# Output projection of each attention tile moved from behind the loop into the loop

### What is the reference?

```python
attn = jnp.einsum('bhqd,bhkd->bhqk', q, k)
attn = jax.nn.softmax(attn.astype(jnp.float32), axis=-1)
attn = _fq_unsigned(attn, axis=-1)
out = jnp.einsum('bhqk,bhkd->bhqd', attn, v)
out = jnp.transpose(out, (0, 2, 1, 3)).reshape(B, N, C)
return out @ Wp + bp
...
x = x + _L1_xattn_ref(_layernorm(x, axis=-1), ...)
x = x + _L1_ffn_ref(_layernorm(x, axis=-1), L1_ffn_weight, L1_ffn_bias)   # x @ ternary(weight).T + bias
```

### Which lines change?

Every finished tile but the last is turned, multiplied with wp and added to the residual while the next tile is in the loop. The turned tile lies in the tile's own PSUM bank, the product in the half of it that the filler transposes used; in the three steps that do this the fillers are left out. ScalarE makes two copies for it, GpSimd one addition, and the GpSimd addition of bp is made in two halves in two steps. Behind the loop the sums of seven tiles are taken with one inverse root for tiles 0 and 1 and one for tiles 2 to 6; the last tile goes through alone. The output goes in five units, and the order of every engine's list behind the loop is a new one.

```diff
+TURN_AT = 9
+COPY_AT = 10
+PROJECT_AT = 11
+MOVE_AT = 13
+ADD_AT = 15
+UNITS = ((0, 1), (2, 3), (4, 5), (6,), (7,))
 ...
-        attT = sb("attT", [P, 2, 2 * C, P])
+        attT = sb("attT", [P, 2, C, P])
+        proj = sb("proj", [P, 2, D])
         x4 = vq
 ...
-        PV_BANKS = [6, 7, 6]
+        PV_BANKS = [6, 7]
 ...
-        PRODUCT_BANKS = [0, 1, 6, 7]
+        TURN_BANKS = [4, 5, 2, 3, 4]
+        PRODUCT_BANKS = [0, 1, 0, 1, 5]
 
 ...
+            def add_projection(t):
+
+                pool.wait_ge(proj_moved, t + 1)
+                pool.wait_ge(x3b_ready, 2 * t + 2)
+                g.tensor_tensor(xs[:, t, :], proj[:, t % 2, :], xs[:, t, :], ALU.add).then_inc(x3_ready, 1)
+
             def attention(t, k):
                 for u in range(H):
                     exp_bias(t, u)
                     if not (first_tile(t) and u < UNPACK_LAG):
                         unpack(*before(t, u, UNPACK_LAG))
-                    if u == BIAS_AT:
-                        g.tensor_tensor(xs[:, t, :], xs[:, t, :], bp_b[:, :], ALU.add).then_inc(x3b_ready, 1)
+                    if u in (BIAS_AT, BIAS_AT + 1):
+                        part = slice((u - BIAS_AT) * P, (u - BIAS_AT + 1) * P)
+                        g.tensor_tensor(xs[:, t, part], xs[:, t, part], bp_b[:, part], ALU.add).then_inc(x3b_ready, 1)
+                    if u == ADD_AT and not first_tile(t):
+                        add_projection(t - 1)
 
             pool.wait_ge(ld_b, 48)
             pool.wait_ge(h3_ready, NT)
             pool.wait_ge(qinv_ready, 2)
 ...
-            def fourth_root(g2):
-                pool.wait_ge(sums4_ready, g2 + 1)
-                inverse_root(G * g2, G * g2 + G, rstd4)
-
-            def scatter_output(g2):
-
-                pool.wait_ge(x4_ready, g2 + 1)
-                for t in range(G * g2, G * g2 + G):
+            def fourth_root(i):
+                pool.wait_ge(sums4_ready, ROOTS[i][1])
+                inverse_root(*ROOTS[i], rstd4)
+
+            def scatter_output(i):
+
+                pool.wait_ge(x4_ready, i + 1)
+                for t in UNITS[i]:
                     g.indirect_dma_start(out_rows, bass.IndirectOffsetOnAxis(ap=token_of[:, t:t + 1], axis=0),
                                          x4[:, t, :], None).then_inc(stored, 16)
 
-            for u in range(H - UNPACK_LAG, H):
+            fourth_root(0)
+            for u in range(H - UNPACK_LAG, H - 2):
                 unpack(NT - 1, u)
-            for g2 in range(NG):
-                fourth_root(g2)
+            fourth_root(1)
+            for u in range(H - 2, H):
+                unpack(NT - 1, u)
             pool.wait_ge(ld_order, 16)
-            for g2 in range(NG):
-                scatter_output(g2)
+            scatter_output(0)
+            scatter_output(1)
+            fourth_root(2)
+            for i in range(2, len(UNITS)):
+                scatter_output(i)
 ...
+            def copy_att(t):
+
+                act.wait_ge(attT_full, t + 1)
+                if t >= 2:
+                    act.wait_ge(proj_full, t - 1)
+                a.copy(attT[:, t % 2, :, :].rearrange("p c q -> p (c q)"),
+                       ps[:, PV_BANKS[t % 2], 0:D]).then_inc(attT_ready, 1)
+
+            def move_projection(t):
+
+                act.wait_ge(proj_full, t + 1)
+                if t >= 2:
+                    act.wait_ge(x3_ready, t - 1)
+                a.copy(proj[:, t % 2, :], ps[:, PV_BANKS[t % 2], D:2 * D]).then_inc(proj_moved, 1)
+
             def attention(t, k):
                 for u in range(H):
                     head_exp(t, k, u)
+                    if u == COPY_AT and not first_tile(t):
+                        copy_att(t - 1)
+                    if u == MOVE_AT and not first_tile(t):
+                        move_projection(t - 1)
 
             tiles(act, attention)
 
-
-            def copy_att(g):
-                copy_group(g, attT_full, attT, TURN_BANKS[g], proj_full, attT_ready)
-
-            def copy_h4(g):
-                copy_group(g, h4T_full, hT, TURN_BANKS[g], tern_full, h4T_ready)
-
-            copy_att(0)
-            copy_att(1)
-            copy_att(2)
-            copy_att(3)
-            for g in range(NG):
-                copy_h4(g)
+            def copy_h4(i):
+
+                act.wait_ge(h4T_full, i + 1)
+                if i >= 2:
+                    act.wait_ge(tern_full, i - 1)
+                n4 = len(UNITS[i]) * C
+                a.copy(hT[:, i % 2, 0:n4, :].rearrange("p c q -> p (c q)"),
+                       ps[:, TURN_BANKS[i], 0:n4 * P]).then_inc(h4T_ready, 1)
+
+            copy_h4(0)
+            copy_h4(1)
+            copy_att(NT - 1)
+            for i in range(2, len(UNITS)):
+                copy_h4(i)
 ...
+            def add_projection(t):
+
+                dve.wait_ge(proj_full, t + 1)
+                dve.wait_ge(x3b_ready, 2 * t + 2)
+                v.tensor_tensor(xs[:, t, :], ps[:, PV_BANKS[t % 2], D:2 * D], xs[:, t, :], ALU.add).then_inc(x3_ready, 1)
 ...
             tiles(dve, attention)
-            invert_sums(NT - 1)
-
-            def fourth_norm(g):
-                dve.wait_ge(rstd4, g + 1)
-                norm_tiles(G * g, G * g + G, h4_ready)
-                step(v.tensor_tensor(x4[:, G * g:G * g + G, :], xs[:, G * g:G * g + G, :],
-                                     bt_b[:, :].unsqueeze(1).broadcast_to([P, G, D]), ALU.add))
-
-            def add_projection(g):
-                dve.wait_ge(proj_full, g + 1)
-                step(v.tensor_tensor(tokens_of(xs, g), ps[:, PRODUCT_BANKS[g], :], tokens_of(xs, g), ALU.add))
-                group_sums(g).then_inc(sums4_ready, 1)
-
-            def add_ternary(g):
-                dve.wait_ge(tern_full, g + 1)
-                v.tensor_tensor(tokens_of(x4, g), ps[:, PRODUCT_BANKS[g], :], tokens_of(x4, g), ALU.add).then_inc(x4_ready, 1)
-
-            dve.wait_ge(x3b_ready, NT)
-            add_projection(0)
-            add_projection(1)
-            divide(NT - 1, NT - 1)
+
+            def unit(a, i):
+                return a[:, UNITS[i][0]:UNITS[i][-1] + 1, :].rearrange("p t d -> p (t d)")
+
+            def fourth_sums(lo, hi):
+
+                for t in range(lo, hi):
+                    v.bn_stats(stats[:, t, :], xs[:, t, :]).then_inc(dve_done, 1)
+                n[0] += hi - lo
+                dve.wait_ge(dve_done, n[0])
+                for t in range(lo, hi):
+                    v.bn_aggr(mv[:, t, :], stats[:, t, :]).then_inc(sums4_ready, 1)
+
+            def fourth_norm(i):
+
+                dve.wait_ge(rstd4, [k for k, (lo, hi) in enumerate(ROOTS) if lo <= UNITS[i][0] < hi][0] + 1)
+                norm_tiles(UNITS[i][0], UNITS[i][-1] + 1, h4_ready)
+
+            def output_base(i):
+                step(v.tensor_tensor(x4[:, UNITS[i][0]:UNITS[i][-1] + 1, :], xs[:, UNITS[i][0]:UNITS[i][-1] + 1, :],
+                                     bt_b[:, :].unsqueeze(1).broadcast_to([P, len(UNITS[i]), D]), ALU.add))
+
+            def add_ternary(i):
+                dve.wait_ge(tern_full, i + 1)
+                v.tensor_tensor(unit(x4, i), ps[:, PRODUCT_BANKS[i], 0:len(UNITS[i]) * D], unit(x4, i), ALU.add).then_inc(x4_ready, 1)
+
+            last_tile = NT - 1
+            dve.wait_ge(x3_ready, NT - 1)
+            fourth_sums(0, 2)
+            fourth_sums(2, 4)
             fourth_norm(0)
-            add_projection(2)
+            invert_sums(last_tile)
+            fourth_sums(4, 7)
+            output_base(0)
+            output_base(1)
             fourth_norm(1)
-            add_projection(3)
+            add_ternary(0)
+            divide(last_tile, last_tile)
             fourth_norm(2)
-            add_ternary(0)
+            output_base(2)
+            add_ternary(1)
             fourth_norm(3)
-            for g in range(1, NG):
-                add_ternary(g)
+            add_projection(last_tile)
+            dve.wait_ge(x3_ready, NT)
+            fourth_sums(last_tile, NT)
+            output_base(3)
+            fourth_norm(4)
+            output_base(4)
+            for i in range(2, len(UNITS)):
+                add_ternary(i)
 ...
+                if u == 0 and t >= 2:
+                    pe.wait_ge(proj_moved, t - 1)
                 if fillers:
-                    idle = ps[:, PV_BANKS[k % NS], D:2 * D].bitcast(BF16)
+                    idle = ps[:, PV_BANKS[t % 2], D:2 * D].bitcast(BF16)
 ...
+            def att_turn(t):
+
+                pe.wait_ge(att_ready, t + 1)
+                for c in range(C):
+                    last = m.transpose(ps[:, PV_BANKS[t % 2], c * P:(c + 1) * P], att[:, t, c * P:(c + 1) * P], identf[:, :])
+                last.then_inc(attT_full, 1)
+
+            def project(t, c):
+
+                if c == 0:
+                    pe.wait_ge(attT_ready, t + 1)
+                    pe.wait_ge(scaled_wp, 1)
+                last = m.matmul(ps[:, PV_BANKS[t % 2], D:2 * D], attT[:, t % 2, c, :], wp_s[:, c, :],
```

(102 more changed lines are left out.)

### What did one profiled run look like?

How to read it: one execution, slowest core, us unless ns; L and a number is a source line. 1 busy time by engine, 2 the same in 40 slices (tenths; PEclk the granted TensorE clock), 3 DMA queues, 4 the chain that set the end, 5 groups by cost and what they waited for, 6 DMA issues and landing times.

```text
span 317.1 us, 6178 instructions
## 1 busy us (share of the span) xinstructions
PE 221.9 (70%) x2126; PEld 153.4 (48%) x2156; DVE 255.5 (81%) x387; ACT 203.6 (64%) x347; POOL 175.1 (55%) x348
## 2 busy tenths in 40 slices
PE   4992289676525855687777777787777777769880
PEld 3440257464313741055555555555555555558660
DVE  2561879958779499889999999999999999974940
ACT  1100013535485636799999999999999999992210
POOL 2370244536642101376776777777677777775374
PEclk9998558959655695579999999999999999999997
DMA  7925000007999609979999999899999989994012
GB/s 251 307 96 142 1 1 2 0 0 134 168 193 185 117 0 182 175 150 163 130 181 156 134 178 164 142 182 151 164 154 157 169 128 182 170 134 100 0 52 80
DMA packets 133806, 41.04 MB, mean 129 GB/s; under 512 B 126352, under 2 KB 132880, under 8 KB 133776
## 3 DMA queue, kind: packets, MB, share of 16 engines
q1 hardware_dynamic: 131680, 37.24, 66.3%
q0 software_dynamic: 768, 2.10, 1.8%
q10 hardware_dynamic: 1328, 1.32, 1.3%
HBM read 5.25 MB, written 2.10 MB: 23 GB/s over the span
## 4 chain that ended last, share of the span: by engine, by line
ACT 37%; DVE 17%; issue 15%; POOL 12%; PE 12%; DMA 6%; ACTq 0%; POOLq 0%; DVEq 0%
ACT ctx L627 19%; ACT ctxT L627 16%; PE ps L1104 4%; DMA ksplit<-in_x 3%; PE ps L1215 3%; POOL out L492 3%; POOL ebias L456 2%; POOL scratch L400 2%; POOL gates L467 2%; DMA xs<-scratch 2%; POOL rstd L406 2%; DVE nmax L946 1%; PE ps L1207 1%; DMA scratch<-ksplit,dest 1%; DVE xs L839 1%
## 5 line engine op out<-in xcount | busy, mean ns | idle before, releaser
L946 DVE TENSOR_REDUCE nmax<-ps 128x1 f32<-128x1024 f32 x128 | 152.5, 1219 | 7.5 <-PE ps L1233 6.8
L1233 PE MATMUL ps<-keysT,kv 128*128 128x512 bf16 x226 | 75.6, 410 | 39.5 <-ACT ctx L627 21.4
L467 POOL CAST gates<-ksplit 128x512 int16<-128x512 uint8 x128 | 77.8, 609 | 14.0 <-DMA ksplit<-ctxT 4.6
L627 ACT ACTIVATE ctx<-ps,ebias,qscale 128x1024 uint8<-128x1024 f32 x64 | 76.6, 1200 | 6.1 <-POOL ebias L456 6.0
L627 ACT ACTIVATE ctxT<-ps,ebias,qscale 128x1024 uint8<-128x1024 f32 x64 | 76.4, 1198 | 1.7 <-POOL ebias L456 1.7
L456 POOL TENSOR_SCALAR ebias<-nmax,qscale 128x1 f32<-128x1 f32 x128 | 33.9, 265 | 40.5 <-DVE nmax L946 36.9
L1257 PEld LDWEIGHTS ps<-identb 128*128 128x128 bf16 x484 | 37.3, 99 | 31.6 <-POOL gates L467 3.8
L1257 PE MATMUL ps<-identb 128*128 128x128 bf16 x484 | 47.3, 221 | 2.2 <-DVE krest L984 1.1
L1233 PEld LDWEIGHTS ps<-keysT,kv 128*128 128x128 bf16 x256 | 15.1, 99 | 51.5 <-ACT ctx L627 23.7
L520 ACT COPY hT<-ps 128x256 f32<-128x256 f32 x11 | 4.1, 372 | 48.0 <-PE ps L1096 48.0
L1264 PE MATMUL ps<-vals,ksplit 128*128 128x16 f16 x512 | 22.3, 170 | 0.0
(11 more groups left out here) (182 smaller groups left out, 328.5 us busy)
## 6 DMA issues: line engine op xcount, KB each, us to landing
keysT<-zeros SPq DMA_DIRECT2D x4, 512.0 KB, 8.1
ctx<-in_ctx SPq DMA_DIRECT2D x2, 512.0 KB, 4.8
ksplit<-in_x ACTq DMA_DIRECT2D x1, 1024.0 KB, 10.4
xs<-scratch SPq DMA_DIRECT2D x1, 1024.0 KB, 5.8
wkv_s<-in_L_xattn_Wkv SPq DMA_DIRECT2D x1, 512.0 KB, 8.4
ksplit<-ctx SPq DMA_TRANSPOSE x32, 3.8
ksplit<-ctxT SPq DMA_TRANSPOSE x32, 3.8
bkv_b<-in_L_xattn_bkv ACTq DMA_DIRECT2D x1, 256.0 KB, 10.8
```

Of the source, the lines that this page charges most:

```text
L467: g.tensor_copy(byteT[:, w % PT, part, :, :], rawT[:, w % PAIRS, part, :].bitcast(U8).rearrange("p b (q j) -> p b j q", j=2)).then_inc(unp ...
L627: a.activation(probs, s_in, ACT.Exp, bias=ebias[:, u % 4:u % 4 + 1], scale=qscale[:, t, u:u + 1], accum_out=lsum[:, t, u:u + 1]).then_inc( ...
L946: v.tensor_reduce(nmax[:, u % 4:u % 4 + 1], score_banks(k, u), AX.X, ALU.max, negate=True).then_inc(max_ready, 1)
L1233: last = m.matmul(ps[:, bank + b, :], qT[:, t, u // 2, :], keysT[:, u % 2, u // 2, 512 * b:512 * b + 512], start=True, stop=True)
```

### How fast was the old version?

| | |
|---|---|
| time, median of 3 runs | 317.69 us |
| time of the profiled execution | 318.95 us |
| its span | 317.1 us |
| busy in the span: TensorE, VectorE, ScalarE, GpSimd | 221.9, 255.5, 203.6, 175.1 us |
| busy of ScalarE and VectorE from 255 to 270 us, in the loop | 14.57 and 14.69 of 15 us |
| last exponential of the loop ends | 285.65 us |
| GpSimd unpack (L467), mean | 609 ns |
| GpSimd inverse root: sum and power (L405, L406), means | 260 and 841 ns |
| GpSimd issue of one output scatter (L492), share of the chain of waits behind 255 us | 12.9% |

### What was predicted before the run?

The prediction took the loop as bound by a ring from scores to exponential over three score buffers, and the tail by GpSimd's list and scatters. 317.7 + 3 - 8.5 gave 312 us; it predicted 311.7, range 308 to 315.5.

### Faster or slower?

Run time went down by 0.78%.

The changed kernel takes 315.53 us (median of 20 runs, 313.41 to 316.97) against 317.91 us (20 runs) for the kernel before, measured beside it. The ratio is 0.9922, 95% interval 0.9901 to 0.9942, so the change makes the kernel 0.8% faster, by 2.4 us. The profiled execution took 315.23 us, its span is 313.5 us.

The account below looks back on a forecast made before the run.

Parts of the forecast that it names:

- a change within 1%: Whole kernel: the outcome of a time within 1% of the kernel before, given a chance of 0.13.
- What makes it faster: Behind the loop: seven projections leave the tail, so GpSimd is free for scatters 10 us earlier than before.
- The cost in the loop: Loop: two ScalarE copies cost 0.74 us a tile, about 0.3 given back; about 0.45 a tile, 3 us in all.
- The gain behind the loop: Behind the loop: the last scatter's issue ends at 305.4 us in place of 313.7, 8.5 us less.
- the step that failed: Behind the loop: after two roots and six unpackings GpSimd is free at about 293 us, units 0 and 1 ready near then.
- the 12.4 forecast: Scatter train on GpSimd: eight scatters 10.1 us, the third root 1.3 between them, about 1 us waiting for the last tile.
- the forecast's 23.1: Stretch from the loop's end to the span's end: 23.1 us, with the forecast gain of 8.5 us there.
- The slow side: Copies and add stall the loop in full, 10 us; last tile's work queues on TensorE, tail gives only 5: 322.5 us.

### Why was the prediction right in its direction and wrong in its size?

The forecast was 311.7 us, 308 to 315.5, from 317.69 us before; measured were 315.53, a gain of 2.4 us where 6.0 had been forecast. The 0.8% also falls in the outcome that the forecast gave a chance of only 0.13, a change within 1%.

- **What makes it faster: right.** The prediction put the gain on the early start of the scatters on GpSimd. With the last tile's inverse root put ahead of all scatters, and nothing else changed, the first scatter started 16.2 us behind the loop, and at 318.1 us the kernel was as slow as before the change (ratio 1.0003). The main cause of the measured outcome is this: the first scatter starts 10.0 us behind the loop instead of 17.9, which shortens what follows the loop by 5.1 us after a longer train of scatters is paid for, and the loop, longer by the projection work, takes 2.6 us of that back.
- **The cost in the loop: right, in part by luck.** Forecast were 3 us, as 0.74 us of copies on ScalarE a tile less 0.3 regained, or 5.2 less 2.1 for seven tiles. The traces show 2.6 us, and with the loop's projection work left out the loop was 2.9 us shorter. The parts were sized otherwise than thought: a copy lasts 0.36 us but takes a slot of 0.27 (14 of them, 3.8 us), and ScalarE's waits shrank by 1.2 us. The two errors largely cancel. That split is read from the rows; no run parted the copies from GpSimd's addition.
- **The gain behind the loop: wrong, and the step that failed.** Forecast was 8.5 us; it is 5.1. The step was: GpSimd "is free for scatters at about 293 ... units 0 and 1 should be ready near then", with about 1 us of waiting later. On the scale of the loop's end that is 7.4 us behind it. GpSimd was free after 8.4 us, since the root over five tiles took 2.2 us (0.58 and 1.60) and not 1.1, and then waited 1.63 us for the first unit. (The 1.1 us was a mean over roots of all shapes; the one over two tiles took 1.0.) The train of eight took 13.0 us instead of the 12.4 forecast, with holes of 0.64 and 1.87 us. A start 2.6 us later and a train 0.6 us longer make 3.2 of the 3.4 us that are missing.
- **Where these waits came from.** The prediction added up GpSimd's list and took the other engines' work as ready. Their lists run in order. VectorE's sum of the third unit stood behind the last tile's normalisation, which waits for the last tile's root; with that sum moved ahead of the normalisation the stretch behind the loop fell by 1.6 us (to 24.9 us, 313.5 us in all). The first scatter's unit and the second unit stood behind two things that end together: the second unit's normalisation, which waits for the root over five tiles and which VectorE's list has ahead of the first unit's sum, and the first unit's product at half of TensorE's clock (3.19 us instead of 1.97). With filler transposes on TensorE alone the kernel took 315.51 us and the first scatter started no sooner, though there the second product met the lower clock in place of the first; with the root over five tiles split, on top of the moved sum, it took 313.63 us, nothing gained either; with the split root, the moved sum and the fillers the first scatter started 0.9 us sooner than without the fillers, and the stretch behind the loop fell by 0.8 us more, in one trace of each. Apart from that, the first sums stood behind GpSimd's last addition of the loop: with the loop's projection work left out the first scatter started 9.0 us behind the loop and not 10.0. The shortest stretch behind the full loop was 24.2 us, 1.1 us more than the forecast's 23.1; there the last unpackings on GpSimd hold TensorE.
- **The slow side.** The forecast's worst case, 322.5 us (its terms, 317.7, 10 and 5, add up to 322.7), had the last tile's turn, product, root and second product queue on TensorE. They did not set the end directly: the last scatter's unit was ready at 306.5 us, 2.6 us before its scatter began at 309.07. They held the last four scatters only through VectorE's list, the 1.6 us above.

The removed work also had a use that the prediction missed: before the change TensorE's granted clock stayed at 2.4 GHz behind the loop up to the issue of the last scatter at 313 us, while the projections filled the wait. Taking them away let it fall to 1.2 GHz for some 7 us, and with 52 filler transposes around that wait it stayed at 2.4 GHz there.

### What carries over to other kernels?

When the end is a train of transfers on one engine, first ask when its first member can start, and then walk the in-order list of each engine that feeds it: a ready piece of work behind one that waits costs as much as slow work, and moving one line recovered 1.6 us here. If a delay has two causes that end together, taking one away may show nothing; here only both edits together showed a gain, 0.8 us between two traces. Cut a trace at the end of the loop before comparing: +2.6 and -5.1 us would have looked like a change of 2.4 us that did little.

### What did the runs show that was not expected?

GpSimd and VectorE slow each other down. In the kernel with the split root GpSimd's unpackings took 602 to 610 ns each, but two that ran beside VectorE's additions of 128x512 with both operands in SBUF took 1159 and 1063 ns, and the second of those additions 979 ns in place of 660. The view of line 476 in a stretch of that trace:

```profile
L476 POOL CAST gates<-ksplit x2: 1063/1111/1159, 290.1 to 291.2; 128x512 int16<-128x512 uint8 x2
```

Roots fit this. In the kernel before the change the power over two tiles took 0.72 us with VectorE all but idle, and 1.33 us beside an addition of 128x512 with both operands in SBUF:

```profile
291.37 0.72 POOL L406 TENSOR_TENSOR rstd<-vareps,half 128x2 f32<-128x2 f32 x1
...
298.05 1.33 POOL L406 TENSOR_TENSOR rstd<-vareps,half 128x2 f32<-128x2 f32 x1
298.13 0.69 DVE L1002 TENSOR_TENSOR vq<-xs,bt_b 128x512 f32<-128x512 f32 x1
```

In the changed kernels the power over one, two and three tiles took 0.58, 0.72 and 0.89 us; over five tiles, beside such additions, 1.60 us, where some 0.15 us a tile would give about 1.2 (an estimate from these three). The Trainium skill, "GPSIMD Engine Reference", section "1. Specifications", says that GpSimd's SBUF interfaces are shared with VectorE and that instructions of VectorE with two SBUF inputs contend for them; these rows agree. VectorE's normalisations were slow beside GpSimd too. In the changed kernel the normalisation of two tiles took 1.30 us beside the unpackings and 0.73 us when none ran, while the unpackings took 0.60 to 0.67 us each:

```profile
289.13 1.30 DVE L952 TENSOR_SCALAR hs<-xs,mv,rstd 128x256 f32<-128x256 f32 x2 [0.26 <-POOL rstd L415]
...
297.19 0.73 DVE L952 TENSOR_SCALAR hs<-xs,mv,rstd 128x256 f32<-128x256 f32 x2
```

So work moved onto GpSimd has no fixed price in a stretch where VectorE adds from SBUF.
